# Layer norm of the first node pass: the subtraction of the mean moves from VectorE to ScalarE, and VectorE's order changes

### What does this kernel compute?

```python
def _layernorm(x, axis=-1, eps=1e-05):
    m = jnp.mean(x, axis=axis, keepdims=True)
    v = jnp.var(x, axis=axis, keepdims=True)
    return (x - m) / jnp.sqrt(v + eps)

h = jnp.maximum(_layernorm(x, axis=-1), 0.0)
x = x + _L0_gnn_ref(h, edge_index, ...)      # y = x @ self_W + both aggregates
h = jnp.maximum(_layernorm(x, axis=-1), 0.0) # this norm is in the pass
x = x + _L1_gnn_ref(h, edge_index, W, b)     # h @ W.T and h / sqrt(degree) are begun in the pass
```

### Which lines change?

`mean` takes the place of `center` in this pass: VectorE sums the features and multiplies by -1/64. `center_and_square` on ScalarE then adds that as a bias, node by node, 16 activations of 128x64 that read PSUM and write `off`, ahead of the Square. In VectorE's order `scaled(e - 1)` moves ahead of `variance(e)`; `rests(e + 1)` stays where it was.

```diff
@@ -984,8 +984,8 @@
         self.sum, self.off, self.sq = sb("sum", [P, CJ]), sb("off", [P, CJ, D]), sb("sq", [P, CJ, D])
         self.var, self.dev = sb("var", [P, 2, CJ]), sb("dev", [P, 2, CJ])
         self.inv = sb("inv", [P, 2, CJ])
-        self.centered, self.squared, self.var_made, self.dev_made = (
-            sem(x) for x in ("centered", "squared", "var_made", "dev_made"))
+        self.centered, self.squared, self.var_made, self.dev_made, self.meaned = (
+            sem(x) for x in ("centered", "squared", "var_made", "dev_made", "meaned"))
 
     def vector(self, dve, link, c, x, out, degree=None):
 
@@ -997,6 +997,17 @@
         link(dve.tensor_reduce(self.sum[:, :], x, AX.X, ALU.add))
         link(dve.tensor_scalar(self.sum[:, :], self.sum[:, :], 1.0 / D, None, ALU.mult))
         dve.tensor_tensor(self.off[:, :, :], x, wide(self.sum[:, :], D), ALU.subtract).then_inc(self.centered, 1)
+
+    def mean(self, dve, link, c, x):
+        link(dve.tensor_reduce(self.sum[:, :], x, AX.X, ALU.add))
+        dve.tensor_scalar(self.sum[:, :], self.sum[:, :], -1.0 / D, None, ALU.mult).then_inc(self.meaned, 1)
+
+    def center_and_square(self, act, c, x):
+        ready(act, self.meaned, c)
+        for j in range(CJ):
+            ins = act.activation(self.off[:, j, :], x[:, j, :], ACT.Identity, bias=self.sum[:, j:j + 1])
+        ins.then_inc(self.centered, 1)
+        self.square(act, c)
 
     def variance(self, dve, link, c, degree=None):
         if degree is not None:
@@ -1302,7 +1313,8 @@
 
                 turn0.scalar(act, 0, y_ready)
                 for e in range(CH):
-                    norm.square(act, e)
+                    act.wait_ge(y_ready, e + 1)
+                    norm.center_and_square(act, e, sums(e % 2))
                     if e + 1 < CH:
                         turn0.scalar(act, e + 1, y_ready)
                     norm.root(act, e)
@@ -1338,12 +1350,13 @@
                 for e in range(CH):
                     u = e % 2
                     dve.wait_ge(y_ready, e + 1)
-                    norm.center(dve, link, e, sums(u))
+                    norm.mean(dve, link, e, sums(u))
+                    dve.wait_ge(norm.meaned, e + 1)
                     if e + 1 < CH:
                         rests(e + 1)
-                    norm.variance(dve, link, e, ga[e % NL][:, :, D])
                     if e:
                         scaled(e - 1)
+                    norm.variance(dve, link, e, ga[e % NL][:, :, D])
                     if e >= 2:
                         dve.wait_ge(turn1.turned, 2 * (e - 1))
                     norm.normed(dve, link, e, h1[u][:, :, :]).then_inc(h1_made, 1)
```

### Where does the old version spend its time?

One profiled execution on the slowest core, in us unless ns is written; L12 is line 12 of the kernel. 1 busy time (PEld: TensorE's weight loads), 2 busy tenths in 40 slices (PEclk: granted clock), 3 DMA queues, 4 the chain that ended last, 5 costly groups with the idle time before them and its releaser, 6 DMA issues. The chain is left out here.

```text
span 10931.1 us, 123161 instructions
## 1 busy us (share of the span) xinstructions
PE 6678.0 (61%) x34010; PEld 5289.4 (48%) x34010; DVE 6955.7 (64%) x16828; ACT 3330.2 (30%) x6808; POOL 6157.2 (56%) x5978
## 2 busy tenths in 40 slices
PE   3556666666365763332653333358888988886776
PEld 2445555555355552222552222246666666665665
DVE  6978888888598872222982222246676877776665
ACT  0122222222497430000330000037774433331111
POOL 0057777777366007776007777731114777776777
PEclk8777777777688995555665555567778999995555
DMA  5334343222444871111551111123332222232222
GB/s 205 110 125 129 124 127 88 78 79 74 136 123 125 302 248 29 33 33 45 216 203 40 40 40 40 40 78 133 134 135 82 69 71 70 71 74 67 73 74 67
DMA packets 725443, 1100.63 MB, mean 101 GB/s; under 512 B 285262, under 2 KB 417424, under 8 KB 717410
## 3 DMA queue, kind: packets, MB, share of 16 engines
q1 hardware_dynamic: 472064, 599.71, 18.2%
q0 software_dynamic: 194960, 237.16, 8.5%
q10 hardware_dynamic: 57796, 256.44, 5.7%
HBM read 652.73 MB, written 468.34 MB: 103 GB/s over the span
## 5 line engine op out<-in xcount | busy, mean ns | idle before, releaser
L1971 POOL DMA_INDIRECT m_got<-ends,m_who x784 | 745.4, 951 | 802.4 <-DVE m_who L2071 563.8
L1597 PE MATMUL s2d_p_row<-s2d_at,s2d_hot_turned 128*128 128x208 f16 x3136 | 554.8, 366 | 783.2 <-DVE s2d_found L1763 775.7
L1496 POOL DMA_INDIRECT s2d_ends<-h,index_a x784 | 815.9, 1041 | 239.1 <-issue 237.0
L1597 PEld LDWEIGHTS s2d_p_row<-s2d_at,s2d_hot_turned 128*128 128x128 f16 x3136 | 419.7, 139 | 892.6 <-issue 457.1
L1405 POOL DMA_INDIRECT gcn_got<-scaled,index_a x392 | 376.0, 959 | 679.6 <-POOLq L66 560.5
L2008 PE MATMUL m_p_m<-weights_edge_w,m_at 32*128 32x16 f32 x784 | 181.8, 368 | 840.7 <-DVE m_m L2084 839.4
L2392 POOL TENSOR_TENSOR v_hx<-v_x,weights_bias 128x1024 f32<-128x1024 f32 x50 | 119.4, 2390 | 933.9 <-DMA out_nodes<-v_ob 919.5
L806 POOL DMA_INDIRECT agg_b<-d2s_rows,index_b x392 | 422.1, 1077 | 325.5 <-DVE d2s_rows L941 229.0
L2008 PEld LDWEIGHTS m_p_m<-weights_edge_w,m_at 32*128 32x128 f32 x784 | 174.1, 323 | 885.1 <-issue 882.8
L2079 DVE TENSOR_TENSOR m_m<-m_p_m,m_got 128x64 f32<-128x64 f32 x98 | 22.0, 225 | 911.7 <-DMA m_got<-ends,m_who 911.7
L1412 POOL DMA_INDIRECT gcn_delta<-gcn_rows,index_a x392 | 471.6, 1203 | 126.2 <-issue 119.8
(11 more groups left out here) (503 smaller groups left out, 22071.4 us busy)
## 6 DMA issues: line engine op xcount, KB each, us to landing
hx<-v_hx ACTq DMA_DIRECT2D x50, 1152.0 KB
s2d_fl<-flags_a SPq DMA_DIRECT2D x98, 512.0 KB
d2s_fl<-flags_b SPq DMA_DIRECT2D x98, 512.0 KB
ends<-e_row ACTq DMA_DIRECT2D x50, 768.0 KB
tx<-v_tx ACTq DMA_DIRECT2D x50, 528.0 KB
agg_a<-zeros POOLq DMA_DIRECT2D x25, 1040.0 KB, 41.8
agg_b<-fill_b SPq DMA_DIRECT2D x25, 1040.0 KB, 6.7
o_ga<-agg_a SPq DMA_DIRECT2D x50, 520.0 KB
```

Source lines behind the costliest of these rows:

```text
L1496: pool.indirect_dma_start(ends[g % NG][:, k, j, :], None, table, slots_of(index, j, g, k)).then_inc(gathered[g % NG][k], 16)
L1597: ins = pe.matmul(p_row[:, i, 0:S.HI], hot_turned[u][:, j, k * P:(k + 1) * P], at[u][:, w, j, :], start=(w == 0 and j == 0), stop=(w == 1 ...
L1971: pool.indirect_dma_start(got[r][:, k, j, :], None, ends, bass.IndirectOffsetOnAxis(who[r][:, k, j:j + 1], 0)).then_inc(gathered[r], 16)
```

### How long did it take before?

| what | value |
|---|---|
| median of 3 runs | 10926.6 us (10920.04 to 10941.52) |
| profiled execution: time, span | 10932.65 us, 10931.1 us |
| busy over the span: TensorE, VectorE, ScalarE, GpSimd | 61%, 64%, 30%, 56% |
| the pass: first and last subtraction (L999) start at | 3536.4 and 4049.1 us, 50 in all |
| the pass, 3787 to 4047 us: TensorE, VectorE, ScalarE busy | 201.53, 227.03, 111.37 of 260 us |
| same stretch: granted TensorE clock, busy share of the DMA engines | 0.99, 0.83 |

### Faster or slower?

Run time went up by 1.5%.

The changed kernel takes 11,090.3 us (median of 4 runs, 11,085.6 to 11,095.9) against 10,928.2 us: a ratio of 1.0149, 95% interval 1.0135 to 1.0162. It is slower by 162 us, 3.2 us for each of the 50 chunks.

A forecast was written before the change was run, and what follows sets the result against it. The prediction took a ring of dependences across ScalarE, VectorE and TensorE to bound the pass. From 10,928.2 us, +3.3 and -0.85 us a chunk made +125 us in 50 chunks; with 15 us for clock, 11,066 us, range 11,030 to 11,170.

The forecast's parts named there:

- the ring: Changed pass: chunks hang together through ScalarE, VectorE and TensorE; the activations enter this chain, net +2.5 us a chunk.
- not alone in setting the period: Changed pass: VectorE, busy 227 of 260 us, shares in setting the 10.39 us period, being idle 0.98 us before the sum.
- The price of an activation: ScalarE between copy-out and Square: about 0.2 us for each small activation, some 3.3 us for sixteen.
- The gain from the order: VectorE between root and reciprocal: the scaling of chunk e - 1 leaves this stretch, gaining about 0.85 us a chunk.
- The mis-sized term: TensorE's matmuls in the ring: some loss of clock may add 0 to 2 us a chunk; 15 us put in overall.
- the likeliest case: Whole kernel: predicted time 11,066 us; slower by over 0.2% had chance 0.93.
- The strongest other side: Changed pass: VectorE alone sets the period, ScalarE's activations hide; 2.2 us a chunk less, 10,817 us; chance of faster 0.04.

### Why was the prediction right?

**The main cause.** The change is slower by 162 us because it put 3.38 us of ScalarE's work, 16 activations of 128x64, into the ring of dependences that sets the pace of the pass, and took off VectorE a subtraction of 1.22 us that didn't lie in that ring. In the ring each step waits for the one before: ScalarE copies one chunk out and squares the next, VectorE sums the squares, ScalarE takes the root, VectorE normalizes, TensorE turns and multiplies, ScalarE copies that out. The period of a chunk rose by 3.51 us on the mean, from 10.51 to 14.02: 3.38 for the activations, 0.80 less by the new order of VectorE, and about 1 us by TensorE's clock, which fell. With the same 16 activations put where ScalarE had been idle, the kernel took as long as before (ratio 1.0003); with 8 of the 16 left on ScalarE the loss was 72 us in place of 162.

**VectorE was busy for 87% and still not alone in setting the period.** The prediction read this from VectorE's idle 0.98 us ahead of the sum of squares in each chunk, and from the Square, which waited for ScalarE's own copy-out and not for the subtraction. It held: relieved, VectorE just waited longer for the Square, 4.2 us a chunk in place of 1.0.

**The price of an activation** was taken from a twin in another stage, eight of the same shape out of PSUM in 1.74 us, and put at 3.3 us for 16. Measured: 3.38. The Trainium skill, "ScalarE: Activation LUTs", section "What ACT_TABLE_LOAD costs", gives 280 ns + 0.833 ns per column for an activation with a bias per partition, and an overlap of 93 ns; by that 64 columns would be an estimated 240 ns each and 16 of them 3.9 us. The trace has 0.21 us each, so the twin was the better guide. The Trainium skill, "ScalarE: Activation LUTs", section "Rules for kernel authors", puts an addition on VectorE, for its speed per element in bf16. This case agrees with the advice, 1.22 us for one VectorE instruction with a broadcast against 3.38 us, but not for that reason: one ScalarE instruction over as many float32 elements, the Square, takes 1.06 us. What costs here, by these numbers, is that the mean differs from node to node, which takes ScalarE 16 instructions.

**The gain from the order**: the scaling of the chunk before, 1.22 us on VectorE, leaves the stretch between root and reciprocal. Put at 0.85 us, measured 0.80 (from the start of the root to the reciprocal 0.33 us in place of 1.13). Done alone, with the subtraction still on VectorE, this order made the kernel 26 us faster (ratio 0.9975); there VectorE's own work caught the gain at 0.49 us a chunk.

**The sum of the ring**, from the 10.39 us of a steady chunk before, was thus 10.39 + 3.38 - 0.80 = 12.97 us; with filler matmuls in TensorE's gap, which held the clock at 0.99, a chunk took 13.05.

**The mis-sized term is the clock.** The prediction gave "0 to 2 us a chunk" as possible, on matmuls that lie in the ring, and put in 15 us in all. Between 14.02 and the 13.05 us with the gap filled lie 0.97 us a chunk, some 48 us; the filler gave back 42 of them in the pass and about 31 in the whole time. The granted clock fell from 0.99 to 0.85. TensorE now stands idle for 3.85 us a chunk ahead of the product with base_w (it adds h @ W to the sums of the next chunk), because the copies that it needs are behind 16 activations and a Square in ScalarE's order; the product then takes 3.4 and 3.8 us in two chunks of the trace, in place of 2.05. In a chunk of the changed kernel's trace it begins at 3801.97 us and would at full speed have ended at 3804.02, ahead of the normalizing at 3804.46; as it is, it ends at 3805.36, and TensorE begins to turn the normalized chunk only at 3805.19, as the last of these matmuls run. A product that had slack so came into the ring, and that is the larger part. In the 28 chunks that lie whole between 3600 and 4000 us the turning begins 0.83 us after the normalizing on the mean, in the kernel before 0.05. The matmuls that were in the ring already, which the prediction had in mind, give the remaining 0.2 us: in the next chunk the turning itself takes 1.91 us in place of 1.04. So the direction and the place of the loss were foreseen, and its size and main path were not.

The Trainium skill, "TensorE: Matmul & The Clock Gate", section "What's actually happening", states that the engine's slow state (1.2 GHz) is the default, and that activity brings it to 2.4 GHz. The runs agree in direction: with gaps of 1.3, 2.2 and 3.85 us ahead of that product the mean clock was 0.99, 0.93 and 0.85.

The clock cost some 33 us more than was put in, and this is the main reason why the time came out 24 us above the likeliest case, inside the range; the stages outside the pass were 14 us shorter in the profiled execution, and a single one of them, with the same code, differed by 15 us between the trace of the kernel before and that of another kernel of this case (1077.8 and 1062.4 us).

**The strongest other side**, that VectorE alone sets the period, ScalarE's activations hide in its idle time and 10,817 us result, failed on the place and not on the amount: ScalarE had the idle time, and in it the same work was free, but the subtraction must stand ahead of the Square and so can't be there. The group of the kernel before, 3600 to 4000 us, that shows it (125.9 us in 38 chunks, 3.3 us each):

```profile
L1193 ACT COPY o_t_t<-o_t_p 128x512 f32<-128x512 f32 x152 | 80.8, 583 | 125.9 <-PE o_t_p L1185 125.9
```

### What carries over to other kernels?

Ask of a moved instruction not which engine has more idle time but which side of the ring it lands on: ScalarE was busy for 43% and had 3.3 us free per chunk, yet work between its copy-out and its Square cost its full length. Try the halves of a change apart; here the reordering alone was a gain of 0.25%, and the move buried it. When a ring grows longer, TensorE's idle time and with it the clock belong to the bill, and the matmuls to check are those that end just ahead of what they must be ready for.

### What did the runs show of the hardware?

More work made the pass shorter: 2.6 us of repeated matmuls per chunk, put where TensorE had stood idle, lifted the mean granted clock of the pass from 0.85 to 0.99 and cut its period from 14.02 to 13.16 us. And VectorE's sum out of PSUM took 1.22 us, as before, also where ScalarE's added activations were reading PSUM at the same time.
